# Copying a pair's transposes ahead of the next group's roots, and four blocks of zeros between the pairs of the prologue

## The diff under test

ScalarE copies the transposes of a pair before it takes the roots of the next group. PE multiplies four blocks of zeros ahead of every pair of the prologue but the first, 48 in all. The zeros, the 110 at the start too, now go to bank 4, which nothing else uses in the prologue.

```diff
+WARM_PAIR = 4
...
             for q in range(NP):
                 n = PAIRS[q][0] // GT + 1
+                act.wait_ge(xn_turned, q + 1)
+                evict_turned(q, bank[q % 2], xT_ready)
                 if PAIRS[q][0] % GT < 2 and n < G:
                     layernorm_roots(n)
-                act.wait_ge(xn_turned, q + 1)
-                evict_turned(q, bank[q % 2], xT_ready)
                 if q >= 1:
                     evict_zu(q - 1)
...
             pe.wait_ge(warm_ready, 1)
-            for n in range(WARM):
-                mm(bank[7][0:P, 0:P], zero_b[:, :], zero_b[:, :], start=True, stop=True)
+            def multiply_zeros(n):
+                for _ in range(n):
+                    mm(bank[4][0:P, 0:P], zero_b[:, :], zero_b[:, :], start=True, stop=True)
+
+            multiply_zeros(WARM)
...
             for q in range(NP):
+                if q >= 1:
+                    multiply_zeros(WARM_PAIR)
                 pe.wait_ge(xn_ready, PAIRS[q][-1] + 1)
```

## The computation

```python
xn = _layernorm(x, axis=-1)                 # x: (3125, 256)
...
ZU = jnp.einsum('nd,kdr->knr', Z, U)        # Z = xn, K=4 heads, R=16: a row of 64 per node
zs = ZU[:, src, :]                          # gathered for 53125 edges
zd = ZU[:, dst, :]
logits = (zs * zd).sum(-1) / scale
...
x = x + gnn(xn) + mix(xn[None])[0]
x = x + ffn(_layernorm(x)[None])[0]
```

## The kernel as it stood

| what | value |
|---|---|
| median of 3 runs (lowest to highest) | 905.95 us (898.36 to 908.57) |
| the profiled execution: its time, its span | 911.14 us, 909.3 us |
| busy: PE, VectorE, ScalarE, GpSimd | 58%, 67%, 26%, 63% |
| mean granted PE clock | 0.678 |
| chain that ended last: GpSimd, issue, VectorE, PE | 50%, 20%, 11%, 11% |
| GpSimd's wait for the zu table, before its first gather | 41.1 us |
| four transposes of a pair in the chain (L879) | 0.83 us |
| edge rows' positions ready on VectorE (L1277); first scatter on GpSimd (L565) | 119.4 us; 125.4 us |
| first gather (L550); last gather landed | 47.75 us; 573.6 us |

### One profiled run, no edit

One profiled execution on the slowest core, in us unless ns is written; L12 is line 12 of the kernel. 1 busy time (PEld: TensorE's weight loads), 2 busy tenths in 40 slices (PEclk: granted clock), 3 DMA queues, 4 the chain that ended last, 5 costly groups with the idle time before them and its releaser, 6 DMA issues.

```text
span 909.3 us, 9083 instructions
## 1 busy us (share of the span) xinstructions
PE 527.2 (58%) x2445; PEld 371.1 (41%) x2446; DVE 609.5 (67%) x1602; ACT 234.7 (26%) x522; POOL 577.3 (63%) x608
## 2 busy tenths in 40 slices
PE   8857658446760465736710277703796278888840
PEld 8847633212320234413410144602475166666630
DVE  5799954598971896849930899895468933333317
ACT  2306002031110410131000300411398133343314
POOL 1077777777777777777777777732710567777740
PEclk8555556666775575655675557866595589999985
DMA  7189110414321414114411314121174022323339
GB/s 171 29 317 397 42 25 24 148 27 147 139 51 26 147 26 164 27 26 147 163 26 26 117 52 163 26 105 45 30 233 149 1 81 94 98 93 94 98 118 360
DMA packets 46012, 96.70 MB, mean 106 GB/s; under 512 B 16680, under 2 KB 30201, under 8 KB 44570
## 3 DMA queue, kind: packets, MB, share of 16 engines
q1 hardware_dynamic: 21846, 65.38, 19.7%
q0 software_dynamic: 20384, 29.24, 13.0%
q10 hardware_dynamic: 3748, 1.70, 0.7%
HBM read 52.71 MB, written 44.52 MB: 107 GB/s over the span
## 4 chain that ended last, share of the span: by engine, by line
POOL 50%; issue 20%; DVE 11%; PE 11%; DMA 5%; ACT 2%; POOLq 0%; SPq 0%; DVEq 0%
POOL edge_buf L550 40%; POOL expert_rows L615 4%; POOL zd_rows L565 3%; DMA xn_grad<-xn_table,in_row 2%; PE bank L888 2%; POOL xn_grad L603 2%; PE bank L1063 2%; DVE edge_buf L1480 2%; PE bank L879 2%; PE bank L1130 1%; PE bank L1140 1%; PE bank L1081 1%; PE bank L1027 1%; DVE acc L1735 1%; DVE acc L1738 1%
## 5 line engine op out<-in xcount | busy, mean ns | idle before, releaser
L550 POOL DMA_INDIRECT edge_buf<-zu_table,src_i x416 | 393.8, 947 | 126.8 <-issue 126.8
L962 PE MATMUL bank<-wkv,xT 128*125 128x512 f32 x100 | 77.6, 920 | 91.4 <-DVE hbuf L1341 90.2
L1005 PE MATMUL bank<-w_sb,hbuf 128*125 128x256 f32 x100 | 43.0, 572 | 92.2 <-DVE acc L1358 92.2
L1450 DVE TENSOR_TENSOR zd_buf<-bank,edge_buf 128x512 f32<-128x512 f32 (+1 forms) x54 | 33.7, 667 | 83.6 <-DMA edge_buf<-zu_table,src_i 81.7
L1699 DVE TENSOR_TENSOR zd_buf<-bank,hbuf 128x256 f32<-128x256 f32 x56 | 23.8, 424 | 79.5 <-PE bank L1140 79.5
L1480 DVE TENSOR_TENSOR_SCAN edge_buf<-bank,s_last,edge_buf 128x84 f32<-128x84 f32 (+1 forms) x272 | 74.3, 352 | 0.0
L1409 DVE TENSOR_TENSOR_SCAN zd_buf<-bank,z_last,zd_buf 128x84 f32<-128x84 f32 (+1 forms) x256 | 73.3, 364 | 0.0
L615 POOL DMA_INDIRECT expert_rows<-zd_buf,out_row x56 | 57.1, 1019 | 23.9 <-issue 14.6
L962 PEld LDWEIGHTS bank<-wkv,xT 128*125 128x125 f32 x100 | 24.2, 267 | 114.7 <-DVE hbuf L1341 91.6
L603 POOL DMA_INDIRECT xn_grad<-xn_table,in_row x56 | 55.1, 984 | 21.3 <-issue 16.1
L705 ACT ACTIVATE bank<-zd_buf 128x512 f32<-128x512 f32 (+1 forms) x54 | 31.1, 584 | 141.4 <-DVE zd_buf L1450 94.3
(11 more groups left out here) (384 smaller groups left out, 1143.2 us busy)
## 6 DMA issues: line engine op xcount, KB each, us to landing
zd_rows<-hbuf SPq DMA_DIRECT2D x1, 13312.0 KB, 47.5
edge_states<-edge_buf SPq DMA_DIRECT2D x4, 3024.0 KB, 10.3
zd_buf<-zd_rows SPq DMA_DIRECT2D x4, 2688.0 KB, 9.3
edge_buf<-zu_table,src_i POOLq DMA_INDIRECT x416, 2.4
edge_buf<-expert_rows SPq DMA_DIRECT2D x4, 1280.0 KB, 9.8
acc<-in_x SPq DMA_DIRECT2D x5, 560.0 KB
xn_table<-edge_buf SPq DMA_DIRECT2D x5, 560.0 KB
out<-acc SPq DMA_DIRECT2D x5, 560.0 KB
```

The lines of the kernel that those rows point to most:

```text
L550: gp.indirect_dma_start(out=slot[c % 2][:, j, 0:KR], out_offset=None, in_=zu_dram, in_offset=bass.IndirectOffsetOnAxis(ap=src_i[:, AT[c] + ...
L962: mm(bank[t % 2][0:P, :], xT[:, c, t * P:(t + 1) * P], wkv[:, c, :], start=c == 0, stop=False)
L1005: mm(y_psum, hT[:, g % 2, m, u * P:(u + 1) * P], w2_sb[:, m, :], start=m == 0, stop=False)
L1450: v.tensor_tensor(zd[:, o:o + w, :], zd_piece[u % 2][0:Q, 0:w * KR].rearrange("p (j f) -> p j f", f=KR), st[:, o - z0:o - z0 + w, 0:KR], A ...
```

## Timing with the edit

The edit saved 0.62% of the run time.

| | median | lowest to highest | runs |
|---|---|---|---|
| before | 905.43 us | 898.36 to 910.41 | 20 |
| with the change | 898.75 us | 897.56 to 901.58 | 20 |

The ratio is 0.9938 (95% interval 0.9919 to 0.9958), which is 5.6 us of 905; the medians lie 6.7 us apart. The spread says as much as the medians. The 20 executions of before lie in two clusters, 5 at 898.4 to 900.9 and 15 at 903.9 to 910.4. All 20 with the change lie about where the first cluster lies. The two profiled executions took 911.14 and 900.74 us, so the pair of profiles shows 10.4 us, more than the medians do: the one of before is above all 20 of its kernel, and the one after is above its median by 2.0 us.

What follows compares the result with a forecast made beforehand. GpSimd was taken to set the length, its gathers waiting on PE's prologue. A full clock hold would save 12 us; a hold through most of the prologue was put at 7 us saved, giving 899 us, range 890 to 909.

Steps and rivals of the forecast that it cites:

- GpSimd's first gather sets the length: GpSimd's gathers wait for the whole stored zu table, so moving the prologue's end moves the kernel's end by about as much.
- VectorE's edge rows move up too: After the prologue, VectorE's own work on the edge rows moves up by 8 us and should not hold GpSimd up.
- The gap that starts the low clock: Before the first products PE stands for 2.39 us; when it resumes the clock is 0.50 and stays there.
- The likeliest case: In the prologue the clock is held through most of it but not all: 7 us saved, 899 us.
- The full hold: If the clock holds in the prologue, five groups end near 28.3 us, last products near 30.3: 12 us saved.
- The start of products: With ScalarE's copy first, PE's first products can start near 11.6 us instead of 13.80.
- 4.3 us for a group on VectorE: In the prologue VectorE takes 4.3 us, from its statistics on, for a group of two and a half pairs.
- VectorE as the limit: If the clock holds, a prologue pair costs PE about 1.2 us plus 0.34 us of zeros, and VectorE becomes the limit.
- The price of the zeros: Between prologue pairs each zero block costs PE 0.084 us at 2.4 GHz, about 0.11 us at half the clock.
- The other side: In the prologue the clock falls anyway: early start gives 2 us, 12 times four zeros cost 5 us, ending at 909 us.
- a small part of the mixture: PE's prologue work is thin and did not raise the clock before; the added zeros are only a small part of it.

## Afterwards

### Why the prediction held, and which of its steps did not

**The main cause.** The change keeps PE's clock at 2.4 GHz through the whole prologue; before, by the spread of its times, it stayed up in some executions only. Where the clock is at 1.2 GHz, a pair of tiles takes PE 2.41 us and PE paces the prologue. At 2.4 GHz it takes 1.49 us with four blocks of zeros, and VectorE paces it up to its last group. In the two profiled executions this brought the last products from 42.7 to 33.1 us, the first gather from 47.75 to 38.48 us, and the time from 911.14 to 900.74 us. Over 20 executions each, the kernel before took 898.4 to 910.4 us in two clusters, and with the change 897.6 to 901.6 us in one.

That the clock does it, and not the earlier start of the products, two traces show between them. With ScalarE's new order alone the first products started at 11.63 us, the clock fell at 15.2 us, the first gather came at 45.41 us and the kernel took 905.48 us. With the old order and 26 blocks of zeros in the long gap alone, the first products started at 13.93 us, the clock stayed up, the first gather came at 38.62 us and the kernel took 898.17 us. The seven kept traces, of before, the change and five variants of it, agree. The clock was up over nearly all of the prologue in four, with first gathers at 38.5 to 41.3 us and times of 898.2 to 902.0 us. It fell in three, with first gathers at 44.3 to 47.75 us and times of 905.5 to 911.1 us.

That the clusters of times are these two courses is argued from that, because only one execution of each kernel has a trace. It fits. With the old order of ScalarE and zeros both in the gap and between the pairs, ten executions lay within 901.25 to 904.35 us, where before spread over 901.9 to 910.9 on the same chip (ratio 0.9951, 0.9925 to 0.9976): the long executions go away without the new order. With one part alone both kinds remain: the order alone gave six at 897.0 to 900.1 us and four at 903.5 to 908.0; the zeros between the pairs alone gave two of ten below 902.5; the gap filled alone gave five of ten below 900.2. None of these three is clear of before by its ratio (0.9968 to 0.9975, each interval with 1 in it); what they show is the spread. All three have the zeros in bank 4, so moving them there is not what takes the long executions away. The full change without the zeros at the start still had three of ten at 905.4 us and over, so these count too, for a reason that stays open. Of 24 further executions of before, the nine with a mean granted clock of 0.68 or more had a median of 900.5 us and the other fifteen 907.0 us. That clock is an average over the whole kernel, and with the gap filled alone it did not tell the short executions from the long ones, so it proves little.

**GpSimd's first gather sets the length.** Held. The prediction said that GpSimd's gathers wait for the whole zu table, so that the prologue's end moves the kernel's end by about as much. The first gather came 9.3 us earlier, the last one landed 9.1 us earlier, and the profiled time fell by 10.4. The rest arose behind the gathers: GpSimd's first read of expert rows came 11.4 us earlier (715.42 against 726.86), after a stretch of 20 us that had a granted clock of 0.72 (from 631 us) instead of 0.61 (from 640 us). That the clock made this difference is not shown.

**VectorE's edge rows move up too.** The prediction said that VectorE's work on the edge rows, which comes after the prologue, moves up and does not hold GpSimd up. Held. The rows' positions were ready at 112.5 us instead of 119.4, 6.9 us earlier (8 were forecast), and GpSimd reached its scatter at 116.0. The margin shrank from 6.0 to 3.5 us and no wait arose. It is not wide: in the trace with the gap filled alone it was 2.8 us (113.7 to 116.5).

**The gap that starts the low clock.** This held in part. The prediction put the fall at PE's 2.39 us of idle time before the first products, where ScalarE waits for the next group's variances. The trace shows it there, and with the zeros between the pairs alone it falls there again in the profiled execution. But the gap is not needed: with ScalarE's new order alone PE did not stand for more than 1.41 us, and the clock still fell at 15.2 us in the profiled execution. And it seems not always enough: the wait is in the program of before whatever the execution, and 11 of 24 took less than 902 us. What decides between the two courses stays open. The timing of the clock did differ from one execution to the next: the same 110 blocks of zeros at the start took 9.28 and 9.40 us in two traces, 8.36 to 8.42 in three and 7.91 in that of the change. That the clock's timing differs from run to run in one kernel is also what the Trainium skill says in "TensorE: Matmul & The Clock Gate", section "What's actually happening". The six traces agree with it.

**The likeliest case, a clock held through most of the prologue but not all, worth 7 us.** This step was wrong, and that its 7 us came out at 6.7 between the medians is luck. In the traced execution of the change the clock was held through all of the prologue: 1.00 in every window from 11.5 to 34 us, eight products in 0.82 us. The full hold had been put at 12 us, which was too much (the next point), and a part of it was taken off for a loss that did not come. The forecast also read one profile as if it stood for all executions. Five of 20 of before already lay at 898.4 to 900.9 us. The other fifteen had a median of 906.8 us, so against these the change is worth 8.0 us; against all 20 it is 6.7. The three runs of before that were at hand (908.57, 905.95, 898.36 us) already held one of the other kind.

**The full hold was to save 12 us.** Over-sized: the profiles show 9.7 at the last products. The start of products was put at 11.6 us and came at 12.00, with x's first tiles 0.5 us later in this execution. The forecast of 4.3 us for a group on VectorE was right (4.39), and so was VectorE as the limit. What was missed is the tail. The last tile was normalised at 29.47 us (28.3 forecast), and PE needed 3.6 us more, not 2: VectorE delivers a group's tiles in a burst (0.35 us a tile) and PE takes 1.49 us a pair, so PE is the one behind at the end.

**The price of the zeros.** Mis-sized. The prediction took 84 ns for each block of zeros at 2.4 GHz, from 110 in 9.28 us, where the granted clock reads 1.00. By their lengths those 110 ran at both levels. Windows of before show 27 of them in 2.87 us early on, 106 ns each, and later 20 in 1.00 us:

```profile
1.00:4.00 3.00, 2.87 (x27) 2.87 (x28) 0.08 (x2) 1.49 (x2) 2.64 (x11) 1.00 0.66 179
7.00:8.00 1.00, 1.00 (x20) 1.00 (x19) 1.00 (x4) 0.00 (x0) 0.00 (x0) 1.00 1.08 266
```

Four zeros between pairs cost 0.23 us of the chain at the high clock (58 ns each) and 0.42 at the low one (105 ns), so the 0.11 us at the low clock was right.

**The other side, a clock that falls all the same with the zeros as pure cost.** It did not happen in the traced execution of the change, and none of the 20 took longer than 901.6 us. With the zeros between the pairs alone it did for 14 us, at 0.42 us a pair, and then the clock came back, which the prediction, calling the zeros a small part of the mixture, had not reckoned with.

### What to carry to other kernels

If the times of one kernel fall into two clusters, compare the duration of one PE instruction in a stretch that PE paces. Here a factor of two (0.82 and 1.58 us for the same eight products) was the clock. A change there is judged over ten or more executions, since one profile shows one cluster only. Zeros in PE's gaps can pay where another engine is the limit at the high clock and their cost at the low clock stays small. Here it took zeros at the start, zeros between the pairs, and the long gap closed or filled; with any one of the three left out, some executions still took 905 us and more.

### What the runs showed of the hardware that was not expected

- PE can be busy without a break and stay at 1.2 GHz: 5.00 of 5.00 us busy from 33 to 38 us at 0.50, with ScalarE's new order alone, and the same from 13.80 to 38 us before. The work of a pair is four 125-column transposes and eight products of 64 columns behind weight loads of 125. In "TensorE: Matmul & The Clock Gate", Part 4, the Trainium skill says of transposes that they do not count as busy time in the way other matmuls do. The stretch at 0.50 is in line with that, but no run here tells the transposes from the narrow products, and the next point has the same work at 1.00.
- The same work kept a clock that was already high, with PE busy only 2.80 of 4.00 us from 22 to 26 us (26 blocks of zeros in the long gap, nothing else changed). With ScalarE's new order alone it did not, and there too the clock was up when the first products began. So neither PE's busy share nor the level at the start tells by itself which clock a stretch will have.
- The granted clock can read 1.00 in the first windows of a profile while PE runs at the low level. With no zeros at the start it read 1.00 in every window up to 34 us, while a pair's transposes took 0.83 us at 11.70 us and its products 1.58 at 12.54, which is the low level to the hundredth. In the first microseconds go by durations.
